# Issuing layer 0's low query transfers of the first two blocks from ScalarE instead of SyncE

**Trace summary.** How to read it: one execution, slowest core, us unless ns; L and a number is a source line. 1 busy time by engine, 2 the same in 40 slices (tenths; PEclk the granted TensorE clock), 3 DMA queues, 4 the chain that set the end, 5 groups by cost and what they waited for, 6 DMA issues and landing times.

```text
span 525.3 us, 7145 instructions
## 1 busy us (share of the span) xinstructions
PE 496.8 (95%) x2318; PEld 337.0 (64%) x2318; DVE 331.2 (63%) x461; ACT 301.6 (57%) x459; POOL 203.8 (39%) x160
## 2 busy tenths in 40 slices
PE   8799698978999999999999999999999999899997
PEld 7556356655767677675767686667676776426776
DVE  4648756486748773887568764977487748834211
ACT  2166251627883687448863887278836884347580
POOL 6207003630563337611843076505633351005462
PEclk9999895989999999999999999999999999959999
DMA  8952614060505350343116240615051500600011
GB/s 259 231 181 52 167 36 103 0 163 0 121 3 125 95 124 15 83 122 83 41 41 158 62 96 0 162 40 120 3 127 49 121 4 0 158 4 0 1 41 40
DMA packets 36511, 42.40 MB, mean 81 GB/s; under 512 B 15634, under 2 KB 19348, under 8 KB 36484
## 3 DMA queue, kind: packets, MB, share of 16 engines
q1 hardware_dynamic: 34788, 41.07, 30.9%
q10 hardware_dynamic: 1696, 1.00, 0.8%
HBM read 11.41 MB, written 5.24 MB: 32 GB/s over the span
## 4 chain that ended last, share of the span: by engine, by line
PE 75%; DVE 6%; POOL 5%; ACT 5%; issue 4%; SPq 3%; DMA 1%; POOLq 0%; DVEq 0%; ACTq 0%
PE psP L468 9%; PE psP L470 8%; PE psP L469 8%; PE psS L630 6%; PE psS L597 5%; PE psA L475 4%; PE psA L477 4%; PE psA L476 4%; PE psF L742 3%; PE psF L646 3%; PE psS L634 3%; PE psP L646 3%; PE psF L649 3%; PE psP L649 2%; SPq L369 2%
## 5 line engine op out<-in xcount | busy, mean ns | idle before, releaser
L1479 POOL TENSOR_TENSOR h_lo<-h_f,h_hi 128x512 fp32r<-128x512 f32 x64 | 86.4, 1365 | 167.8 <-ACT h_hi L976 167.5
L1232 DVE TENSOR_REDUCE mx<-psS 128x8 f32<-128x512 f32 x128 | 82.4, 685 | 23.8 <-PE psS L597 12.9
L995 ACT ACTIVATE probs<-psS 128x512 f32<-128x512 f32 x128 | 70.3, 594 | 44.4 <-PE psS L634 18.3
L597 PE MATMUL psS<-kb_hi,q_hi 128*128 128x512 f32 x128 | 55.9, 471 | 4.0 <-DVE mx L1232 2.0
L630 PE MATMUL psS<-qs,ks 128*128 128x512 f32 x120 | 50.7, 438 | 5.7 <-DMA qs<-q_lo 5.3
L468 PE MATMUL psP<-n_hi,w_hi 128*128 128x512 f32 x128 | 52.4, 409 | 1.1 <-DVE n_lo L1272 0.6
L970 ACT ACTIVATE h_f<-psP,b1f 128x512 f32<-128x512 f32 x64 | 44.0, 687 | 12.9 <-PE psP L470 8.9
L469 PE MATMUL psP<-n_lo,w_hi 128*128 128x512 f32 x128 | 50.2, 392 | 0.0
L470 PE MATMUL psP<-n_hi,w_lo 128*128 128x512 f32 x128 | 50.1, 392 | 0.0
L630 PEld LDWEIGHTS psS<-qs,ks 128*128 128x128 f32 x120 | 23.1, 192 | 28.4 <-issue 12.4
L468 PE MATMUL psP<-h_hi,w_hi 128*128 128x512 f32 x96 | 40.8, 425 | 0.0
(11 more groups left out here) (171 smaller groups left out, 1063.9 us busy)
## 6 DMA issues: line engine op xcount, KB each, us to landing
qs<-q_hi SPq DMA_DIRECT2D x128, 128.0 KB, 2.4
qs<-q_lo SPq DMA_DIRECT2D x64, 128.0 KB, 2.4
x_raw<-in_xT SPq DMA_DIRECT2D x8, 512.0 KB, 4.2
outT<-res SPq DMA_DIRECT2D x16, 256.0 KB, 2.1
raw_w<-in_w1T SPq DMA_DIRECT2D x1, 1024.0 KB, 7.0
raw_w<-in_w2T SPq DMA_DIRECT2D x1, 1024.0 KB, 9.5
ks<-kt_hi_scratch SPq DMA_DIRECT2D x28, 32.0 KB, 2.0
raw_wq<-in_wqT SPq DMA_DIRECT2D x2, 256.0 KB, 4.5
```

The costliest lines, as they stand in the source:

```text
L597: last = pe.matmul(psS[:, c, :], q_hi[l][:, c, tok], kb_hi[l][:, c, :], start=True, stop=not masked)
L995: act.activation(probs[:, p % NPB, :], psS[:, p % 2, :], ACT.Exp, scale=SCALE).then_inc(pr_ready[l], 1)
L1232: dve.tensor_reduce(mx[l][:, i, c * HC:(c + 1) * HC], psS[:, c, :].rearrange("p (h k) -> p h k", k=KEYS), AXX, ALU.max).then_inc(mx_ready[ ...
L1479: pool.tensor_tensor(h_lo[:, g, :], h_f[:, g % NHF, :], f(h_hi[:, g, :]), ALU.subtract).then_inc(h_lo_ready, 1)
```

**Old kernel.**

| what | value |
|---|---|
| time, median of 3 runs | 525.11 us (523.93 to 526.98) |
| the profiled execution's own time | 527.35 us |
| span of that execution in the trace | 525.3 us |
| busy: PE, DVE, ACT, POOL | 496.8, 331.2, 301.6, 203.8 us |
| idle before L630, mostly put down to the q_lo transfers | 5.7 us |
| chain that ended last: PE, SyncE's queue, DMA | 75%, 3%, 1% |

**Task.**

```
# layer 0, x: (4, 1024, 256), ctx: (4, 64, 256)
query, key, value = heads(x @ Wq.T + bq), heads(ctx @ Wk.T + bk), heads(ctx @ Wv.T + bv)
score = einsum('bhqd,bhkd->bhqk', query, key) * scale      # then the mask
attn  = softmax(score)
x     = layernorm(x + heads_back(attn @ value) @ Wo.T + bo) * gamma + beta
# layer 1: attention with a causal mask, residual, layernorm,
# gelu(att @ W1.T + b1) @ W2.T + b2, residual
```

**Patch.** In the first two steps (block 0 and block 1, where no MLP runs yet) SyncE leaves out the four q_lo transfers of layer 0, and ScalarE issues them ahead of its negated maximum. The semaphore and its count stay as they were. The later blocks and layer 1 are untouched.

```diff
--- before.py
+++ after.py
@@ -355,7 +355,7 @@
                 src = maskT[t.batch(), :, tok] if isinstance(t.i, int) else maskT[bass.ds(t.batch(), 1), :, tok].rearrange("b k s -> (b k) s")
                 sp.dma_start(mask_raw[MROW:, :], src).then_inc(loaded["mask"], 16)
 
-            def stack_queries(l, t, tx):
+            def stack_queries(l, t, tx, lows=True):
 
                 if l == 0:
                     wait_alone(sp, sync_passed, (st_ready[1], t.count(PAIRS, -PAIRS)))
@@ -367,9 +367,10 @@
                 for j in range(PPC):
                     for row in (Q_HI, Q_AGAIN):
                         sp.dma_start(f(qs[row:row + QROW, :, j, :]), f(q_hi[l][QROW * j:QROW * (j + 1), :, :])).then_inc(stacked[l], 16)
-                wait_alone(sp, sync_passed, (q_lo_ready[l], t.count(KC, KC)))
-                for j in range(PPC):
-                    sp.dma_start(f(qs[Q_LO:Q_LO + QROW, :, j, :]), f(q_lo[l][QROW * j:QROW * (j + 1), :, :])).then_inc(stacked[l], 16)
+                if lows:
+                    wait_alone(sp, sync_passed, (q_lo_ready[l], t.count(KC, KC)))
+                    for j in range(PPC):
+                        sp.dma_start(f(qs[Q_LO:Q_LO + QROW, :, j, :]), f(q_lo[l][QROW * j:QROW * (j + 1), :, :])).then_inc(stacked[l], 16)
 
             def spread_maximum(t):
 
@@ -433,7 +434,7 @@
 
             def step(tn, tx, ty, tv, to):
                 if tx is not None:
-                    stack_queries(0, tx, tx)
+                    stack_queries(0, tx, tx, tv is not None)
                 if tx is not None and ty is None:
                     late_loads()
                 if tn is not None:
@@ -963,6 +964,12 @@
             for to, src in key_rows(0, 0):
                 act.dma_start(to, src).then_inc(ks_loaded[0], 16)
 
+            def stack_lows(t):
+                wait(act, st_ready[0], t.count(PAIRS, 0))
+                act.wait_ge(q_lo_ready[0], t.count(KC, KC))
+                for j in range(PPC):
+                    act.dma_start(f(qs[Q_LO:Q_LO + QROW, :, j, :]), f(q_lo[0][QROW * j:QROW * (j + 1), :, :])).then_inc(stacked[0], 16)
+
             def gelu(t, g, rounded=True):
                 wait(act, w1_done, t.count(FG, g + 1))
                 if g >= NHF:
@@ -1064,6 +1071,8 @@
                                 wait(act, c1_ready, ty.count(KC, KC))
                                 act.activation(c0[:], att[:], ACT.Square).then_inc(sq_ready[1], 1)
                     return
+                if tv is None:
+                    stack_lows(tx)
                 neg_max_0(tx)
                 for p in range(PAIRS):
                     exponential(0, tx, p, tx)
```

**Outcome.** Change in run time: +0.85%.

The changed kernel took 530.12 us (median of 20 runs, 525.25 to 535.05) against 524.97 us (20 runs, 523.25 to 526.98). The ratio is 1.0085 with a 95% interval of 1.0058 to 1.0111, so it is slower, where a gain of 2 us was forecast.

What follows compares the result with a forecast made beforehand. TensorE was taken to bound most of the kernel, with SyncE's queue bounding the start of layer 0's scores in blocks 0 and 1. Sum: 525.1 - 2.3 + 0.5 - 0.4 = 522.9 us, range 520.3 to 525.6.

Steps and rivals of the forecast that it cites:

- the price of block 0: Block 0, layer 0's scores: no gain expected; 0.5 us charged because the late loads now run beside backed-up transfers.
- The strongest way to the slower side: Block 0: late loads crowd low parts out 3 us or more, clock falls, costing 5 us; about 527.8 us; slower side 0.08.
- block 1's 2.3 us: Block 1, start of layer 0's scores: TensorE starts 2.6 us sooner, taken as 2.3 us since the queues share DMA engines.
- The clock: After block 1's wait: a shorter idle stretch may spare part of the low granted clock, about 0.4 us gained.

**Why the prediction was wrong.**

- **What the change cost.** The kernel became slower, 530.12 against 524.97 us, because in block 0 the low query transfers now share the DMA engines with the loads that SyncE used to issue behind them, above all 2.5 MB of late weights. The last low transfer takes 8.4 us to land instead of 3.7, TensorE starts the scores at 29.24 us instead of 24.89, and it then works at half clock, so that the first sums over the probabilities are 6.1 us late. With the late loads, and what SyncE issues after them, held back until the low parts had landed, and all else as in the changed kernel, the kernel took 524.05 us against 524.50 us before, and the last low transfer landed in 3.96 us.
- **The step that failed: the price of block 0, put at 0.5 us.** The forecast saw that the transfers there were backed up and that the late loads would run beside them, and then charged half a microsecond for it. It looked at when the four issues would end, about 21.1 us against 21.73 us, which held: they ended at 21.43. It did not ask how long the low parts would then take to land beside 1 MB loads: from 26 to 28 us they got 0.13 of 0.67 MB. The measured price is a start 4.35 us later and a low clock of 1.7 us, 6.1 us in all; in a second traced execution it is 5.60 and 1.05 us, 6.65 us in all. With block 0's low parts alone moved, the kernel took 532.84 us against 524.50.
- **The strongest way to the slower side** was named with this very mechanism (crowding for 3 us or more, a falling clock, 5 us, an end at 527.8 us). The mechanism was the right one and its chance was put far too low: slower by over half a per cent got 0.08. Its time came out too low as well, since it still took block 1's 2.3 us off.
- **Block 1 was oversized.** The forecast took 2.3 us off the wait there, by letting TensorE start as soon behind the last q_hi issue as it had started behind the last q_lo issue, 1.75 us. The issues did not keep their pace and the transfers did not keep their landing: SyncE's eight issues took 7.26 us instead of 6.63, and the last one landed 3.8 us after its issue and not 2.3. The stretch fell from 11.01 to 9.90 us. From 56 to 58.32 us of the kernel before, while q_hi and q_lo went out, the queues moved 206 GB/s at a DMA share of 0.91, and in the changed kernel 210 GB/s at 0.98 from 62 to 64.38 us: the engines were busy there already, and a second issuer had little to win. It had something to win further ahead: in both kernels one q_hi issue held SyncE for 2.1 us, and the DMA share fell to 0.06 from 53 to 54 us before the change, while afterwards, with ScalarE's transfers beside SyncE's, it was 0.93 from 58.5 to 60.5 us. That the 1.1 us come from this gap fits the traces, but no run tests it. With block 1's low parts alone moved the kernel took 524.15 us against 524.50, which is no measurable difference.
- **Two queues, one set of engines.** The Trainium skill says in "DMA: Bandwidth & Descriptors", section "Issuing engines are not separate DMA queues", that transfers of all issuing engines end up on the same 16 DMA engines and interleave, and that several issuers only save the issue time. The traces agree: 2.51 us of issues were taken off SyncE in block 1, and 1.1 us came back. The Trainium skill's page "DMA: Bandwidth & Descriptors", section "Queues, rings and completion order", has each DMA engine take turns between the queues it has work for, a packet at a time. The profile's packet counts do not show even turns here: ScalarE's queue moved 1 packet against 79 of SyncE's from 25 to 26 us and 57 against 53 from 26 to 27 us, and no run shows which engines had work from both queues, or whether the profile's packet is the page's. The bytes were further apart than the packets, since from 26 to 28 us ScalarE's packets averaged 1.7 KB and SyncE's 4.1 KB.
- **The clock.** The forecast hoped that a shorter wait in block 1 would spare some of the low clock, 0.4 us. It did not: with block 1's low parts alone moved the wait was 1.90 us instead of 3.21, the clock still stood at 0.50 for the first 2.6 us behind it, and the first sums came 5.88 us behind the first score, against 5.90 us before.

**What to carry to other kernels.**

Moving an issue to another queue also lifts the order between what is moved and what stayed: look for the bulk transfers that used to stand behind it, because they will run beside it and can hold it up. Before splitting issues over two queues, see from the DMA share and the GB/s whether the issuing or the engines set the pace; here a share of 1.08 to 1.17 in block 0 of the kernel before (18 to 24 us) said the engines. If an urgent transfer has to share with bulk, let the bulk wait on the urgent one's semaphore: that one line took the loss away here, and brought no gain beyond it (524.05 against 524.50 us).

**What the runs showed of the hardware that was not expected.**

- A 128 KB transfer issued 0.4 us behind a 1 MB load, on another queue, landed 1.1 us before it (29.19 and 20.39 + 9.9 = 30.3 us), 8.4 us after its issue; with those loads held back it took 4.0 us.
- The granted clock did not follow the length of the wait. In block 0 of the changed kernel it fell to 0.50 at about 28 us, 1.2 us before a standstill of 6.36 us ended; in block 1 it was at 0.50 before a wait of 2.10 us ended (0.50 from 66 to 66.48 us), and before the change a wait of 3.21 us passed at 1.00 and the clock fell when work had begun again (0.94 from 61.5 to 62 us, 0.50 from 62 to 63 us).
- Twenty-two matmuls of 128 columns through the wait of block 0 kept the clock at 1.00 behind it, and the 12 score matmuls and what follows up to the first sums took 4.88 us instead of 6.60 us.
